# Turning the routed tiles of two expert stages on VectorE instead of TensorE

## The chip, the cores and the metric

The kernel runs as one program on one core of a Trainium2 chip. The metric is device microseconds of one execution; lower is better. Engines are named as the profile names them: PE is TensorE (matmul; PEld its weight load), DVE is VectorE, ACT is ScalarE, POOL is GpSimd, SP is SyncE, which here only issues DMA transfers.

## The reference, cut to what matters

Two decoder layers over x of 8 x 512 x 256 float32. Each layer has self-attention, cross-attention and a mixture of experts, each behind a layer norm and added to x. The change touches the two mixtures of experts:

```python
def _L0_ffn_ref(x, router_w, router_b, w1, b1, w2, b2):      # 8 experts, top 2, hidden 512
    probs = softmax(x @ router_w + router_b)
    topk_p, topk_i = top_k(probs, 2)                          # shares made to sum to 1
    for e in range(8):
        w = sum(where(topk_i == e, topk_p, 0))
        out += w * (relu(x @ w1[e] + b1[e]) @ w2[e] + b2[e])

def _L1_ffn_ref(x, gate_w, wg, wu, wd, sg, su, sd):           # 8 experts, top 2, hidden 688
    scores = softmax(x @ gate_w.T)                            # top 2, shares made to sum to 1
    y = sum over e of cw[e] * ((silu(x @ wg[e]) * (x @ wu[e])) @ wd[e])
    y = y + (silu(x @ sg) * (x @ su)) @ sd                    # shared expert, for every row
```

## The kernel before, in words

x stays in SBUF as 32 tiles of 128 rows by 256 columns. In both expert stages the normed rows are scattered by POOL (indirect DMA) into a DRAM buffer `slots_x`, where each expert's rows stand together in tiles of 128. There are up to 71 such routed tiles (`SLOT_TILES`). A stage then takes the routed tiles in order, each with its expert's weights, and the results go back to DRAM, from where a later indirect DMA gathers each row's two results, which DVE adds to x with their shares.

A projection contracts over x's 256 columns, so a tile that was fetched as rows (`xin`, 128 rows on partitions) has to be turned into columns (`xT`, two halves `k` of 128 columns on partitions, `KT = 2`). Before, PE does this: `turn_x` issues two matmuls with the identity into the PSUM bank `xt_ps`, and DVE copies the bank into `xT` (`keep_x`).

The order of the work is written out by hand, each engine's own list in a step per tile, with semaphores between them. In step i:

- SP (lines 1522 to 1562, and 1906 to 1920): in the first stage it waits for `y_kept` of tile i-2, stores that tile, and then fetches tile i+4 into one of four buffers; in the second stage it fetches tile i+2 into one of two buffers and then stores tile i-2. A fetch waits until the tile that had the buffer before was turned (`x_turned`).
- PE (1587 to 1625, and 1977 to 2010): up-projection of tile i (line 1603: 16 matmuls; line 1995: 44 in the second stage), the turn of tile i+1 (lines 1567 and 1963), down-projection of tile i-2 (lines 1613 and 2005).
- DVE (1724 to 1745, and 2117 to 2140): copy of the turned tile i+1 into `xT` (1681, 2057), eviction of the result of tile i-2 (1737, 2131), and then the bias addition to h of tile i (1741), or the products of gate and up (2076 to 2079).
- ACT: in the first stage a copy of the expert's first weights into one of two buffers (1646) and the relu of tile i-1 (1649); in the second stage silu (2030 to 2033), and copies of gate and up weights into a ring of three slots (2025).

The expert of each tile is known only at run time: every four tiles an engine reads a word that holds the next experts (`load_experts`). The first stage's steps 28 and on up to the last run in a hardware loop of four tiles.

The second stage has 16 of the 32 own tiles of the shared expert ahead of the routed ones and 16 behind (`FRONT = 16`). These are made by DVE from x in SBUF, and meanwhile SP loads the weights of all experts (`load`, 1884 to 1893: six experts at once, the last two behind the rows that POOL scatters) and POOL scatters the routed rows (1939). The first routed tile needs all expert weights (`loaded`, `late_loaded`) and all rows placed. The first stage's expert weights are loaded long before, in the first attention stage (`load_weights`, 1759 to 1762).

Of the kernel before, what the change touches and what calls it, by code (L numbers as in the profile page):

```python
# [13 lines left out]
P = 128  # L14
# [1479 lines left out]


def l0_experts(nc, io, g, w1, w2, b1, b2, w1_of, loaded, biases, late, routing):

# [4 lines left out]
    with ExitStack() as ctx:  # L1502
        sb = lambda name, shape, dt=F32: ctx.enter_context(nc.sbuf_tensor("e0_" + name, shape, dt))
        sem = lambda name: g.stage_semaphore("e0_" + name)
        ps = lambda name, shape: ctx.enter_context(nc.psum_tensor("e0_" + name, shape, F32))
        xt_ps, h_ps, y_ps = ps("xt_ps", [P, BANK]), ps("h_ps", [P, 2, BANK]), ps("y_ps", [P, 2, BANK])
        late.norm.psum = ps("late_bank", [P, KT, BANK])
# [8 lines left out]
        x_in = [sem(f"x_in{j}") for j in range(AHEAD)]  # L1516
        x_turned, x_kept, h_done, h_kept, hT_kept, w1_here = (sem(n) for n in ("x_turned", "x_kept", "h_done", "h_kept", "hT_kept", "w1_here"))
# [3 lines left out]
        rows_y = g.slots_y.rearrange("(i p) d -> i p d", p=P)  # L1521

        @block.sync
        def _(sp):
# [37 lines left out]
        def _(pe):  # L1562
            def turn_x(i, j, place):
                pe.wait_ge(x_in[place], (i - place) * (16 // AHEAD) + 16)
                after(pe, x_kept, i)
                for k in range(KT):
                    last = pe.transpose(xt_ps[:, k * P:(k + 1) * P], xin[:, place, k * P:(k + 1) * P], g.ident[:, :])
                last.then_inc(x_turned, 1)

            turn_x(0, 0, 0)  # L1570
            pe.wait_ge(loaded, 16 * 2 * E)

# [18 lines left out]
            def steps(i, place, u, kind):  # L1591
# [5 lines left out]
                if kind or i < N:  # L1597
# [31 lines left out]
        def _(act):  # L1629
            act.wait_ge(loaded, 16 * 2 * E)  # L1630

# [45 lines left out]
        def _(dve):  # L1677
            def keep_x(i, j):
# [4 lines left out]
            keep_x(0, 0)  # L1683
            dve.wait_ge(biases, 32)

# [39 lines left out]
            def steps(i, place, u, kind):  # L1725
# [5 lines left out]
                if kind or i + 1 < N:  # L1731
                    keep_x(i + 1, 1 - j)
                if kind or 2 <= i:
# [14 lines left out]
def l0(nc, io, g):  # L1748

    F = io["L0_ffn_w1"].shape[2]  # L1750
    with ExitStack() as ctx:
# [46 lines left out]
def l1_ffn(nc, io, g, out, own):  # L1798
# [20 lines left out]
    with ExitStack() as ctx:  # L1819
# [35 lines left out]
        block = ctx.enter_context(nc.Block())  # L1855
        rows_x = g.slots_x.rearrange("(i p) d -> i p d", p=P)
        rows_y = g.slots_y.rearrange("(i p) d -> i p d", p=P)

# [19 lines left out]
        def _(sp):  # L1878
# [5 lines left out]
            def load(e, done, rows=None):  # L1884
                behind = lambda n: None if rows is None else rows + 2 * n
                after_rows(behind(0))
                sp.dma_start(wgu[:, e, :, 0, :], io["L1_ffn_wg"][e].rearrange("(k p) f -> p k f", p=P)).then_inc(done, 16)
                after_rows(behind(1))
                sp.dma_start(wgu[:, e, :, 1, :], io["L1_ffn_wu"][e].rearrange("(k p) f -> p k f", p=P)).then_inc(done, 16)
                after_rows(behind(2))  # L1890
# [60 lines left out]
        def _(pe):  # L1951
            experts = []

            def turn_x(i, j, own):
                if own:
                    pe.wait_ge(own_rows, own_no(i) + 1)
                else:
                    pe.wait_ge(x_in[j], (i - FRONT - j) * 8 + 16)
                after(pe, x_kept, i)
                if isinstance(i, int) and i == COUNT_AT + 2:  # L1960
                    pe.wait_ge(counts_kept, 1)
# [10 lines left out]

            pe.wait_ge(ready, 2)
            turn_x(0, 0, True)
            pe.wait_ge(own_loaded, 16 * 5)

            def steps(i, place, u, looped):
                j = place % 2
                if place == 0 and (looped or FRONT <= i < BACK + 2):
                    if not looped and i == FRONT:  # L1980
                        pe.wait_ge(r.placed, 2)
                        pe.wait_ge(loaded, 16 * 4 * (E - LATE))
                        pe.wait_ge(late_loaded, 16 * 4 * LATE)
# [28 lines left out]
        def _(act):  # L2012
# [22 lines left out]
            def steps(i, place, u, looped):  # L2035
                j = place % 2
                sorted_tile = looped or FRONT <= i < BACK
                if place == 0 and sorted_tile:
                    if not looped and i == FRONT:
                        act.wait_ge(r.placed, 2)  # L2040
                        act.wait_ge(loaded, 16 * 4 * (E - LATE))
                        act.wait_ge(late_loaded, 16 * 4 * LATE)
                    experts[:] = load_experts(act, g, u - FRONT_GROUPS)
# [9 lines left out]
        def _(dve):  # L2053
            def keep_x(i, j):
                dve.wait_ge(x_turned, i + 1)
                after(dve, up_done, UNITS * (i - 1))
                dve.tensor_copy(xT[:, j, :], xt_ps[:, 0:D]).then_inc(x_kept, 1)  # L2057

# [3 lines left out]
            def make_own(i, j):  # L2062

                after(dve, x_turned, i - 1)
                normed(x_at(i, j), own_no(i)).then_inc(own_rows, 1)
# [48 lines left out]
            make_own(1, 1)  # L2114
            keep_x(0, 0)

            def steps(i, place, u, looped):
# [3 lines left out]
                if looped or i + 1 < N:  # L2121
                    keep_x(i + 1, 1 - j)
                if looped or 2 <= i:
# [983 lines left out]
```

## Time and profile before

| | |
|---|---|
| median of 3 runs | 2336.68 us (2334.37 to 2342.86) |
| the profiled execution | 2334.51 us, span 2332.8 us |
| PE busy | 2144.3 us, 92% of the span |
| PE weight load busy | 1751.7 us, 75% |
| DVE busy | 1134.1 us, 49% |
| ACT busy | 974.3 us, 42% |
| POOL busy | 660.4 us, 28% |
| mean granted clock of PE | 0.954 of full speed |

The first expert stage lies between about 494 and 788 us, the second between about 1506 us and the end. The span runs from the first to the last instruction; the execution's own time also holds what lies around it. A busy PE is not PE at its peak, as matmuls are pipelined and their ends are modelled; from start to start is what an instruction costs there.

### The profile page before, as it was taken

The page shows a single profiled execution, that of the slowest core. Times are in us where ns is not written, and L with a number is a line of the kernel's source. Part 1 is how long each engine was busy: PE and PEld are TensorE (multiplying, and loading weights), DVE is VectorE, ACT ScalarE, POOL GpSimd, SP SyncE. Part 2 cuts the span into 40 slices and gives each one's busy share as a digit, 9 for nine tenths or more (in the row PEclk, how much of TensorE's full clock was granted, in tenths as well). Part 3 has the DMA queues.
Part 4 walks back from the last instruction along what each step waited for, and adds up shares of the span by engine and source line. Part 5 has one row for each costly group of instructions (what it writes and reads, how often), then busy time and mean ns, then how long its engine had stood idle before and what let it go on. Part 6 is the DMA issues. An engine that isn't in the chain of part 4 may idle for free. (4 is left out here: it accounts for less than half of the span.)

```text
span 2332.8 us, 41875 instructions
## 1 busy us (share of the span) xinstructions
PE 2144.3 (92%) x13788; PEld 1751.7 (75%) x13789; DVE 1134.1 (49%) x3298; ACT 974.3 (42%) x1907; POOL 660.4 (28%) x889
## 2 busy tenths in 40 slices
PE   7997888779999789999999699889999999999998
PEld 5764555568999556666665477789899999999997
DVE  4543787655333477777765255254222222222245
ACT  2221554433444345555554223301455555555310
POOL 1111768743601234444422122127000000000063
PEclk9998999879999869999998799799999999999999
DMA  9940000123222322222221100155111111011043
GB/s 309 386 159 1 1 1 35 48 74 116 71 67 88 82 92 92 92 92 92 92 75 38 57 4 4 57 194 175 37 33 34 34 33 36 31 36 31 27 116 100
DMA packets 153119, 183.46 MB, mean 79 GB/s; under 512 B 27602, under 2 KB 121362, under 8 KB 152850
## 3 DMA queue, kind: packets, MB, share of 16 engines
q1 hardware_dynamic: 137730, 145.34, 19.2%
q0 software_dynamic: 12288, 33.57, 4.7%
q10 hardware_dynamic: 2960, 2.75, 0.5%
q8 instruction: 78, 1.28, 0.2%
q14 instruction: 63, 0.52, 0.1%
HBM read 73.34 MB, written 74.19 MB: 63 GB/s over the span
## 5 line engine op out<-in xcount | busy, mean ns | idle before, releaser
L2549 DVE CUSTOM_DVE_ANT_0 a_s_ps<-a_s_ps,a_causal 128x512 f32<-128x512 f32 (+3 forms) x512 | 241.9, 511 | 123.9 <-PE a_s_ps L2339 122.1
L2472 ACT ACTIVATE a_prob<-a_st_ps 128x512 f32<-128x512 f32 (+1 forms) x384 | 196.9, 526 | 204.6 <-PE a_st_ps L2355 198.3
L1995 PE MATMUL e_up_ps<-e_xT,e_ring 128*128 128x128 f32 x2272 | 276.7, 275 | 0.0
L1995 PEld LDWEIGHTS e_up_ps<-e_xT,e_ring 128*128 128x128 f32 x2272 | 270.6, 192 | 3.7
L1947 POOL DMA_INDIRECT e_wgu<-slots_y,slot x64 | 60.8, 950 | 621.1 <-DMA slots_y<-e_y 576.8
L2030 ACT ACTIVATE e_hT<-e_up_ps 128x512 f32<-128x512 f32 x103 | 61.5, 597 | 370.5 <-PE e_y_ps L2005 363.1
L2025 ACT ACTIVATE e_ring<-e_wgu 128x512 f32 (+2 forms) x355 | 180.8, 531 | 77.8 <-PE e_up_ps L1995 75.9
L2005 PE MATMUL e_y_ps<-e_wd,e_hT 128*128 x852 | 195.7, 379 | 0.0
L2355 PE MATMUL a_st_ps<-rf_qs,a_ks 128*128 128x512 f32 (+3 forms) x512 | 180.4, 396 | 4.1 <-DMA rf_qs<-a_m_lo 2.5
L2339 PE MATMUL a_s_ps<-a_ks,rf_qs 68*128 68x512 f32 (+3 forms) x512 | 160.0, 357 | 23.1 <-DVE a_most L2549 21.7
L2263 POOL TENSOR_SCALAR_AFFINE_SELECT a_prob<-a_prob 128x256 f32<-128x256 f32 x256 | 98.0, 407 | 291.3 <-ACT a_prob L2472 291.1
L2057 DVE COPY e_xT<-e_xt_ps 128x256 f32<-128x256 f32 x103 | 43.7, 424 | 279.6 <-PE e_xt_ps L1963 279.4
L1995 PEld LDWEIGHTS e_up_ps<-e_xT,own_gu 128*128 128x128 f32 x1408 | 166.1, 196 | 11.2 <-DVE e_xT L2057 8.9
L1995 PE MATMUL e_up_ps<-e_xT,own_gu 128*128 128x128 f32 x1408 | 167.3, 280 | 7.8 <-DVE e_xT L2057 7.8
L2005 PEld LDWEIGHTS e_y_ps<-e_wd,e_hT 128*128 128x128 f32 x852 | 156.3, 190 | 18.3
L1603 PEld LDWEIGHTS e_h_ps<-e_xT,e_spare 128*128 128x128 f32 x1136 | 139.5, 196 | 14.4 <-DVE e_xT L1681 6.3
L1603 PE MATMUL e_h_ps<-e_xT,e_spare 128*128 128x128 f32 x1136 | 143.7, 281 | 5.3 <-DVE e_xT L1681 3.6
L2339 PEld LDWEIGHTS a_s_ps<-a_ks,rf_qs 68*128 68x128 f32 x512 | 103.4, 204 | 54.1 <-DVE a_most L2549 41.2
L2355 PEld LDWEIGHTS a_st_ps<-rf_qs,a_ks 128*128 128x128 f32 x512 | 95.9, 202 | 56.6 <-ACT a_prob L2472 26.7
L1613 PE MATMUL e_y_ps<-e_w,e_hT 128*128 x568 | 134.3, 380 | 0.0
L1995 PE MATMUL e_up_ps<-e_xT,e_rows 128*128 128x128 f32 x852 | 118.3, 275 | 0.0
L1649 ACT ACTIVATE e_hT<-e_hT 128x512 f32<-128x512 f32 x71 | 44.8, 631 | 163.1 <-DVE e_hT L1741 163.1
(453 smaller groups left out, 4036.0 us busy)
## 6 DMA issues: line engine op xcount, KB each, us to landing
slots_x<-zero_row SPq DMA_DIRECT2D x4, 8448.0 KB, 50.0
e_xin<-slots_x SPq DMA_DIRECT2D x142, 128.0 KB, 2.0
rf_qs<-late_w SPq DMA_DIRECT2D x128, 128.0 KB, 2.4
a_ks<-late_w SPq DMA_DIRECT2D x120, 128.0 KB, 2.4
slots_x<-e_y SPq DMA_DIRECT2D x71, 128.0 KB, 1.7
slots_y<-e_y SPq DMA_DIRECT2D x71, 128.0 KB, 1.7
e_wgu<-in_L_ffn_wg SPq DMA_DIRECT2D x8, 688.0 KB, 9.8
e_wgu<-in_L_ffn_wu SPq DMA_DIRECT2D x8, 688.0 KB, 11.0
```

The source lines that it names most:

```text
L1603: last = pe.matmul(h_ps[:, j, c * P:(c + 1) * P], w1_of[:, j, k, c * P:(c + 1) * P], xT[:, j, k * P:(k + 1) * P], start=k == 0, stop=k == ...
L1613: last = pe.matmul(y_ps[:, j, 0:D], hT[:, j, c * P:(c + 1) * P], w2[:, e, c, :], start=c == 0, stop=c == C - 1)
L1947: pool.indirect_dma_start(fetched_rows[place // 4][:, place % 4, c, :], None, g.slots_y, bass.IndirectOffsetOnAxis(ap=g.slot[:, t, c:c + 1 ...
L1995: last = pe.matmul(up_ps[:, j, bank, (first + n) * P:(first + n + 1) * P], weights, xT[:, j, k * P:(k + 1) * P], start=k == 0, stop=k == K ...
L2005: last = pe.matmul(y_ps[:, 0:D], hT[:, j, c * P:(c + 1) * P], down[:, c, :], start=c == 0, stop=c == C - 1)
L2025: act.activation(slot_of(unit)[:, :, to:to + n], wgu[:, e, :, half_, at:at + n], ACT.Copy).then_inc(copied, 1)
L2030: act.activation(hT[:, j, 0:BANK], up_ps[:, j, 0, :], ACT.Silu).then_inc(gated, 1)
L2263: below = lambda two: pool.affine_select(out=two, in_=two, compare_op=ALU.is_ge, fill=0.0, base=0, pattern=[[0, 2], [1, P]], channel_multi ...
L2339: last = pe.matmul(s_ps[:, u % 2, off:off + (t + 1) * P], qs[0:ROW_M, head, t * P:(t + 1) * P], ks[0:ROW_M, head, 0:(t + 1) * P], start=Tr ...
L2355: last = pe.matmul(st_ps[:, u % 2, off:off + S - t * P], ks[:, head, t * P:(t + 1) * P], qs[:, head, t * P:], start=True, stop=True)
L2472: act.activation(prob[:, n % 2, u // 3, (u % 3) * BANK:(u % 3) * BANK + cols], st_ps[:, u % 2, 0:cols], ACT.Exp).then_inc(exp_done, 1)
L2549: last = dve.tensor_tensor_reduce(s_ps[:, u % 2, off:off + cols], s_ps[:, u % 2, off:off + cols], causal[:, S - cols:], 1.0, -3.0e38, ALU. ...
```

## The change

Routed tiles of both stages are turned by DVE, in one instruction that transposes 32 x 32 blocks, within 32 partitions. Since that crosses no border of 32 partitions, the rest of the turn is done by the fetch and by the order of rows and columns:

- The fetch reads a tile in pieces of 64 columns (256 bytes), as four column blocks n of 128 rows. Block n goes to partitions 32n to 32n+31, four rows to a partition.
- DVE's transposition then gives in partition 32n+c, half k, the column 64n+32k+c of x, for the rows in the order t, r: place 32t+r holds row 4r+t.
- The weights of the first projections (`w1`, `wg`, `wu`) are loaded in the same order of columns, by one transfer for each half k instead of one for both.
- The store of a result tile puts the rows back into their order (`rows_back`, and `rows_y` in the second stage).

The own tiles of the second stage are still turned on PE, with their rows and the shared expert's weights as before. The second stage's fetch waits for `x_kept`, DVE's turn, and for `x_turned` only in its first two tiles. `x_turned` counts own tiles alone, and `make_own` waits accordingly. In the first stage `xt_ps` and `x_turned` are gone. The diff, cut to its core:

```diff
+SQUARE = 32
+QUADS = P // SQUARE
+def turned_blocks(dve, columns, rows):
+    return dve.transpose(columns.rearrange("p (k t r) -> p t k r", k=KT, t=QUADS),
+                         rows.rearrange("p (t k c) -> p t k c", t=QUADS, k=KT))
 # first stage, SP
-        rows_x = g.slots_x.rearrange("(i p) d -> i p d", p=P)
+        blocks_x = g.slots_x.rearrange("(i p) (n e) -> i n p e", p=P, n=QUADS)
+        rows_back = g.slots_x.rearrange("(i r t) d -> i t r d", t=QUADS, r=SQUARE)
-                after(sp, x_turned, i - AHEAD + 1)
-                sp.dma_start(xin[:, place, :], rows_x[tile_row(i)]).then_inc(x_in[place], 16)
+                after(sp, x_kept, i - AHEAD + 1)
+                sp.dma_start(xin[:, place, :], blocks_x[tile_row(i)]).then_inc(x_in[place], 16)
-                    sp.dma_start(rows_x[tile_row(i - 2)], y[:, j, :]).then_inc(y_out[j], 16)
+                    sp.dma_start(rows_back[tile_row(i - 2)], y[:, j, :]).then_inc(y_out[j], 16)
 # first stage, PE: turn_x and its two calls are gone
-                if kind or i + 1 < N:
-                    turn_x(i + 1, 1 - j, (place + 1) % AHEAD)
 # first stage, DVE
-                dve.wait_ge(x_turned, i + 1)
+                dve.wait_ge(x_in[place], (i - place) * (16 // AHEAD) + 16)
                 after(dve, h_done, i - 1)
-                dve.tensor_copy(xT[:, j, :], xt_ps[:, 0:D]).then_inc(x_kept, 1)
+                turned_blocks(dve, xT[:, j, :], xin[:, place, :]).then_inc(x_kept, 1)
 # weights of the first stage
-                sp.dma_start(w1[:, e], io["L0_ffn_w1"][e].rearrange("(k p) f -> p k f", p=P)).then_inc(loaded, 16)
+                for k in range(KT):
+                    sp.dma_start(w1[:, e, k], io["L0_ffn_w1"][e].rearrange("(n k c) f -> k n c f", k=KT, c=SQUARE)[k]).then_inc(loaded, 16)
 # second stage, SP
+        blocks_x = g.slots_x.rearrange("(i p) (n e) -> i n p e", p=P, n=QUADS)
+        rows_y = g.slots_y.rearrange("(i r t) d -> i t r d", t=QUADS, r=SQUARE)
-                sp.dma_start(wgu[:, e, :, 0, :], io["L1_ffn_wg"][e].rearrange("(k p) f -> p k f", p=P)).then_inc(done, 16)
+                for k in range(KT):
+                    sp.dma_start(wgu[:, e, k, 0, :], io["L1_ffn_wg"][e].rearrange("(n k c) f -> k n c f", k=KT, c=SQUARE)[k]).then_inc(done, 16)
...
-                after(sp, x_turned, i - 1 + FRONT)
-                sp.dma_start(xin[:, j, :], rows_x[i]).then_inc(x_in[j], 16)
+                if isinstance(i, int) and i < 2:
+                    sp.wait_ge(x_turned, FRONT - 1 + i)
+                else:
+                    sp.wait_ge(x_kept, i - 1 + FRONT)
+                sp.dma_start(xin[:, j, :], blocks_x[i]).then_inc(x_in[j], 16)
 # second stage, PE
-                if looped or i + 1 < N:
-                    turn_x(i + 1, 1 - j, is_own(i + 1, looped))
+                if not looped and i + 1 < N and is_own(i + 1, looped):
+                    turn_x(i + 1, 1 - j)
 # second stage, DVE
+                if own:
+                    dve.wait_ge(x_turned, own_no(i) + 1)
+                else:
+                    dve.wait_ge(x_in[j], (i - FRONT - j) * 8 + 16)
                 after(dve, up_done, UNITS * (i - 1))
+                if own:
+                    dve.tensor_copy(xT[:, j, :], xt_ps[:, 0:D]).then_inc(x_kept, 1)
+                else:
+                    turned_blocks(dve, xT[:, j, :], xin[:, j, :]).then_inc(x_kept, 1)
```

## Rows read from the trace of the kernel before

**Rows 1.** Stretches: us, busy PE, PEld, DVE, ACT, POOL (instructions), PEclk, DMA share, GB/s.

```profile
494.00:614.00 120.00, 112.04 (x758) 103.69 (x759) 55.16 (x176) 47.60 (x64) 51.28 (x64) 0.95 0.34 106
614.00:752.00 138.00, 136.32 (x936) 125.83 (x935) 52.62 (x108) 57.70 (x73) 25.91 (x20) 1.00 0.24 75
1508.00:1541.00 33.00, 31.94 (x230) 30.74 (x231) 16.22 (x44) 3.88 (x12) 0.00 (x0) 0.91 1.05 376
1641.00:2196.00 555.00, 554.29 (x4138) 531.29 (x4139) 145.09 (x359) 310.51 (x708) 0.00 (x0) 0.99 0.11 33
```

**Rows 2.** Chain that ended last, share of the span by line.

```profile
PE e_up_ps L1995 21%; PE e_y_ps L2005 11%; PE e_xt_ps L1963 1%; POOL slots_x L1939 1%; DMA slots_x<-e_rows,slot 0%; DVE x_rows L2109 0%; DMA e_xin<-slots_x 0%; DVE e_hT L2076 0%; ACT e_hT L2030 0%; DVE e_wgu L1303 0%; DVE e_xT L2057 0%; DVE e_hT L2079 0%; DVE e_wgu L1264 0%; DVE e_wgu L1318 0%; DVE e_hT L2078 0%
```

**Rows 3.** Timeline of PE, second stage: start us, us, engine line op, tiles.

```profile
1906.86 0.38 PE L1963 MATMUL e_xt_ps<-ident,e_xin 128*128 128x128 f32 x2
1907.08 2.76 PE L2005 MATMUL e_y_ps<-e_wd,e_hT 128*128 x12
...
1914.58 0.38 PE L1963 MATMUL e_xt_ps<-ident,e_xin 128*128 128x128 f32 x2
```

**Rows 4.** Timeline of all engines, first stage's loop; in brackets idle before and releaser.

```profile
703.40 1.95 PE L1603 MATMUL e_h_ps<-e_xT,e_spare 128*128 128x128 f32 x16
...
704.20 0.68 DVE L1741 TENSOR_TENSOR e_hT<-e_h_ps,e_b 128x512 f32<-128x512 f32 x1
...
706.19 1.06 ACT L1646 ACTIVATE e_spare<-late_w 128x1024 f32 x1 [0.65 <-issue]
...
707.48 2.05 PE L1603 MATMUL e_h_ps<-e_xT,e_spare 128*128 128x128 f32 x16 [0.19 <-ACT e_spare L1646]
...
711.31 1.95 PE L1603 MATMUL e_h_ps<-e_xT,e_spare 128*128 128x128 f32 x16
...
715.04 1.95 PE L1603 MATMUL e_h_ps<-e_xT,e_spare 128*128 128x128 f32 x16
```

**Rows 5.** Timeline of PE, start of the first stage.

```profile
496.74 0.69 PE L1567 MATMUL e_xt_ps<-ident,e_xin 128*128 128x128 f32 x2 [8.02 <-DMA e_xin<-slots_x]
497.94 3.78 PE L1603 MATMUL e_h_ps<-e_xT,e_spare 128*128 128x128 f32 x16 [0.52 <-DVE e_xT L1681]
501.52 0.63 PE L1567 MATMUL e_xt_ps<-ident,e_xin 128*128 128x128 f32 x2
502.67 3.78 PE L1603 MATMUL e_h_ps<-e_xT,e_spare 128*128 128x128 f32 x16 [0.52 <-DVE e_xT L1681]
```

**Rows 6.** Groups by line: count, busy us, mean ns, idle before and releasers.

```profile
L1681 DVE COPY e_xT<-e_xt_ps 128x256 f32<-128x256 f32 x71 | 30.1, 424 | 67.6 <-PE e_xt_ps L1567 66.4 <-DVE share L665 0.7 <-issue 0.3
```

**Rows 7.** DMA issues: out<-in, queue, count, KB each, median us to landing.

```profile
e_xin<-slots_x SPq DMA_DIRECT2D x142, 128.0 KB, 2.0
```

**Rows 8.** DMA queues in 4.2:5.8, 620:760, 45:60 and 1508:1640: packets, MB, share.

```profile
q1 hardware_dynamic: 588, 0.13, 38.2%
q10 hardware_dynamic: 559, 0.13, 37.5%
...
q1 hardware_dynamic: 10512, 9.57, 21.4%
...
q1 hardware_dynamic: 5111, 5.67, 107.9%
...
q0 software_dynamic: 3072, 8.39, 17.7%
```

**Rows 9.** Timeline of PE, start of the second stage, and its first routed tile.

```profile
1508.00 7.92 PE L1995 MATMUL e_up_ps<-e_xT,own_gu 128*128 128x128 f32 x44 [0.61 <-DVE e_xT L2057]
...
1632.48 5.07 PE L1995 MATMUL e_up_ps<-e_xT,own_gu 128*128 128x128 f32 x44
1641.71 0.69 PE L1963 MATMUL e_xt_ps<-ident,e_xin 128*128 128x128 f32 x2 [4.16 <-DMA e_xin<-slots_x]
1642.19 5.11 PE L2005 MATMUL e_y_ps<-own_d,e_hT 128*128 128x256 f32 x12
1647.14 1.05 PE L1995 MATMUL e_up_ps<-e_xT,e_ring 128*128 128x128 f32 x8
```

More of the change, by code:

```diff
@@ L1516, in l0_experts @@
         x_in = [sem(f"x_in{j}") for j in range(AHEAD)]
-        x_turned, x_kept, h_done, h_kept, hT_kept, w1_here = (sem(n) for n in ("x_turned", "x_kept", "h_done", "h_kept", "hT_kept", "w1_here"))
+        x_kept, h_done, h_kept, hT_kept, w1_here = (sem(n) for n in ("x_kept", "h_done", "h_kept", "hT_kept", "w1_here"))
         y_done, y_kept, y_out = sem("y_done"), sem("y_kept"), [sem(f"y_out{j}") for j in range(2)]
         block = ctx.enter_context(nc.Block())
-        rows_x = g.slots_x.rearrange("(i p) d -> i p d", p=P)
-        rows_y = g.slots_y.rearrange("(i p) d -> i p d", p=P)
+        blocks_x = g.slots_x.rearrange("(i p) (n e) -> i n p e", p=P, n=QUADS)
+        rows_back = g.slots_x.rearrange("(i r t) d -> i t r d", t=QUADS, r=SQUARE)
         @block.sync
@@ L1562, in _ @@
         def _(pe):
[L1563 to L1571, printed above, removed]
+            pe.wait_ge(loaded, 16 * 3 * E)
             def turn_routed(k):
@@ L1629, in _ @@
         def _(act):
-            act.wait_ge(loaded, 16 * 2 * E)
+            act.wait_ge(loaded, 16 * 3 * E)
             def keep_routed(k):
@@ L1677, in _, with keep_x @@
         def _(dve):
-            def keep_x(i, j):
-                dve.wait_ge(x_turned, i + 1)
+            def keep_x(i, j, place):
+                dve.wait_ge(x_in[place], (i - place) * (16 // AHEAD) + 16)
                 after(dve, h_done, i - 1)
-                dve.tensor_copy(xT[:, j, :], xt_ps[:, 0:D]).then_inc(x_kept, 1)
-            keep_x(0, 0)
+                turned_blocks(dve, xT[:, j, :], xin[:, place, :]).then_inc(x_kept, 1)
+            keep_x(0, 0, 0)
             dve.wait_ge(biases, 32)
@@ L1731, in steps @@
                 if kind or i + 1 < N:
-                    keep_x(i + 1, 1 - j)
+                    keep_x(i + 1, 1 - j, (place + 1) % AHEAD)
                 if kind or 2 <= i:
@@ L1886, in load @@
                 after_rows(behind(0))
-                sp.dma_start(wgu[:, e, :, 0, :], io["L1_ffn_wg"][e].rearrange("(k p) f -> p k f", p=P)).then_inc(done, 16)
+                for k in range(KT):
+                    sp.dma_start(wgu[:, e, k, 0, :], io["L1_ffn_wg"][e].rearrange("(n k c) f -> k n c f", k=KT, c=SQUARE)[k]).then_inc(done, 16)
                 after_rows(behind(1))
-                sp.dma_start(wgu[:, e, :, 1, :], io["L1_ffn_wu"][e].rearrange("(k p) f -> p k f", p=P)).then_inc(done, 16)
+                for k in range(KT):
+                    sp.dma_start(wgu[:, e, k, 1, :], io["L1_ffn_wu"][e].rearrange("(n k c) f -> k n c f", k=KT, c=SQUARE)[k]).then_inc(done, 16)
                 after_rows(behind(2))
@@ L1952, in _, with turn_x @@
             experts = []
[L1954 to L1958, printed above, removed]
+            def turn_x(i, j):
+                pe.wait_ge(own_rows, own_no(i) + 1)
                 after(pe, x_kept, i)
-                if isinstance(i, int) and i == COUNT_AT + 2:
+                if i == COUNT_AT + 2:
                     pe.wait_ge(counts_kept, 1)
@@ L1973, in _ @@
             pe.wait_ge(ready, 2)
-            turn_x(0, 0, True)
+            turn_x(0, 0)
             pe.wait_ge(own_loaded, 16 * 5)
@@ L1981, in steps @@
                         pe.wait_ge(r.placed, 2)
-                        pe.wait_ge(loaded, 16 * 4 * (E - LATE))
-                        pe.wait_ge(late_loaded, 16 * 4 * LATE)
+                        pe.wait_ge(loaded, 16 * 6 * (E - LATE))
+                        pe.wait_ge(late_loaded, 16 * 6 * LATE)
                     experts[:] = load_experts(pe, g, u - FRONT_GROUPS)
@@ L2040, in steps @@
                         act.wait_ge(r.placed, 2)
[L2041 to L2042 removed]
+                        act.wait_ge(loaded, 16 * 6 * (E - LATE))
+                        act.wait_ge(late_loaded, 16 * 6 * LATE)
                     experts[:] = load_experts(act, g, u - FRONT_GROUPS)
@@ L2053, in _, with keep_x @@
         def _(dve):
-            def keep_x(i, j):
-                dve.wait_ge(x_turned, i + 1)
+            def keep_x(i, j, own):
+                if own:
+                    dve.wait_ge(x_turned, own_no(i) + 1)
+                else:
+                    dve.wait_ge(x_in[j], (i - FRONT - j) * 8 + 16)
                 after(dve, up_done, UNITS * (i - 1))
-                dve.tensor_copy(xT[:, j, :], xt_ps[:, 0:D]).then_inc(x_kept, 1)
+                if own:
+                    dve.tensor_copy(xT[:, j, :], xt_ps[:, 0:D]).then_inc(x_kept, 1)
+                else:
+                    turned_blocks(dve, xT[:, j, :], xin[:, j, :]).then_inc(x_kept, 1)
             def normed(to, t):
@@ L2062, in make_own @@
             def make_own(i, j):
-                after(dve, x_turned, i - 1)
+                if i - 2 >= FRONT and not is_own(i - 2, False):
+                    dve.wait_ge(x_kept, i - 1)
+                else:
+                    after(dve, x_turned, own_no(i) - 1)
                 normed(x_at(i, j), own_no(i)).then_inc(own_rows, 1)
@@ L2114, in _ @@
             make_own(1, 1)
-            keep_x(0, 0)
+            keep_x(0, 0, True)
             def steps(i, place, u, looped):
```

6 lines of the change are left out of this document (2 added, 4 removed).

## The prediction

> **What bounds the kernel now.** I read the busy times of the stages first, because a change in one stage is worth what that stage waits for. In the first expert stage (494 to 752 us) and the second (1641 to 2196 us) TensorE is busy nearly all the time, while VectorE is busy 38 to 46% and 26% of it [rows 1]. The chain of waits agrees for the second stage: what ends last runs through the up-projections and down-projections on PE, 32% of the span, and 1% through the turning of x on line 1963 [rows 2].
>
> Then I read the order of time, as a mean says nothing of issue. In a routed tile of the second stage the two turning matmuls start at 1906.86 and the next down-projection at 1907.08, so they hold PE for 0.22 us, though each is recorded as 272 ns or more [rows 3]. The tile period is 1914.58 - 1906.86 = 7.72 us.
>
> In the first stage's loop the period is 711.31 - 707.48 = 3.83 us after the loop boundary and 707.48 - 703.40 = 4.08 us across it. At the boundary PE waits for ScalarE: DVE adds bias to h at 704.20, ACT does the relu behind it and then its weight copy at 706.19, which ends at 707.25; PE starts at 707.48 [rows 4]. That chain doesn't pass through the turn. The tiles between take 3.73 us (715.04 - 711.31), so four take 3 x 3.73 + 4.08 + 0.1 = 15.4 us.
>
> **The change part by part.** *The turn leaves PE.* Second stage: 71 routed tiles x 0.22 = 15.6 us [rows 3], all on the path since PE is at 99.9% there [rows 1]. What is late next is still PE. First stage: the same 0.22, but not at the loop boundaries (ACT's chain keeps its 4.08; about 10 of them) and not behind the stretches where another engine or SP is late; about 48 of 71 tiles give it, 10.5 us. At the stage's start three tiles have no down-projection to hide the turn and the copy: PE starts the turn at 496.74 and the projection only at 497.94, then again 501.52 to 502.67 [rows 5]. DVE now turns ahead, which gives 0.7 for the first and 1.15 for each of the next two: 3 us. Sum for the first stage: 13.5 us.
>
> *The transposition on DVE* replaces a copy of 0.42 us of the same 128x256 elements [rows 6]. No row shows one. Between half a copy, 0.2, and twice the 128x512 addition of 0.68, 1.4 [rows 4], I take 0.4, the copy's own, which moves as many elements. It needs no PE result, only the landed tile and a free xT buffer, so it sits right behind DVE's previous work, where DVE idles (3.84 x 62% = 2.4 us in a tile of the first stage [rows 1], more in the second): any price up to 2.4 us costs nothing. Behind it on DVE wait the y eviction and h of the tile, and behind those the relu and SP's store; as x is fetched four tiles ahead (two in the second stage) it isn't late unless DMA falls behind. SP's fetch now waits for DVE's turn instead of PE's, which comes earlier, so the store queued behind it on SP loses nothing.
>
> *The transfers.* A fetch was 128 packets of 1 KB over 16 engines, landing in 2.0 us [rows 7]; it becomes 512 pieces of 256 B. A store keeps 1 KB rows but its DRAM side has four as the outermost count, as the fetch and the new weight loads have (QUADS). No row of before shows a large transfer of that shape, so I bound it: spread over all sixteen engines, or over four. Prices: in the start-up loads of 64 columns, 588 + 559 packets took (38.2 + 37.5)% x 16 x 1.6 us = 19.4 us, 17 ns each; in the first stage 9.57 MB in 1 KB packets took 21.4% x 16 x 140 = 479 us, 51 ns each; at saturation the shares add to 107.9%, so an engine really moves some 8% faster than these sums [rows 8].
> - Sixteen engines: 32 x 17 + 8 x 51 = 1.0 us of an engine per tile, hidden at either period.
> - Four engines: 128 x 17 + 32 x 51 = 3.8 us, with the 8% 3.5 us. In the second stage's 7.5 us it is hidden. In the first stage the loop would now average (3 x 3.51 + 4.08 + 0.1) / 4 = 3.68 us, so DMA is just at the bound.
>
> I take four, since the pieces are dealt out along that count in the code and column block n goes to partitions 32n to 32n+31 alone; a share of one piece per engine is the natural cut. The Trainium skill (DMA: Bandwidth & Descriptors, section Why a DMA increments its semaphore by 16 and not by 1) says that a transfer runs on the largest number up to 16 that divides both sides' slowest dimensions, and its rules for kernel authors warn of an outermost dimension under 16. By that rule the sum is the four-engine one, against the 1.0 us of sixteen; no row here shows it for these shapes.
>
> First stage on four engines: 13.5 less 1.8 for the first tile (128 x 17 - 8 x 51 ns longer moving), less 1.2 for the last store before the stage's end (32 instead of 8 x 51), less an estimated 2.5 for crossings with scatter and loads around 550 us: 8 us gained.
>
> *The weight loads.* Eight more issues in the first attention stage, beside DMA that is saturated there and wanted only at 494 us: nothing. In the second stage the gate and up weights of eight experts become 32 transfers of 128 x 2752 B = 352 KB. At 376 GB/s over 16 engines (the window from 1508 in [rows 1]) four engines give 94 GB/s, 3.75 us each. Per engine: six early experts 24 x 3.75 + 6 x 704 KB / 376 GB/s = 101 us; two late ones 33.7; the row scatter 17.7% of 132 us = 23.4 [rows 8]. All of it stands ahead of the first fetch in these engines: 1508 + 158 = 1666 at the worst, 1650 if packing gains a tenth; I take 1658. SP's 16 extra issues (0.4 us each) lie in that backlog.
>
> Before, the first tile was turned at 1641.71 and the next up-projection started at 1647.14, after a down-projection that took 5.11 us behind 4.16 us of idle [rows 9] against 2.76 in a running tile [rows 3]. Now that down-projection runs straight after 1637.4, still at speed, and PE then waits for weights (1658), tile (+2) and transposition (+0.4): up-projection at 1660.5, and 3 us longer as after an idle stretch (7.92 against 5.07 us [rows 9]). That is 1663.5 - 1647.1 = 16.4 us lost. On sixteen engines the same steps give 1641.7 + 0.5 = 1642.2: 4.9 us gained.
>
> **Sum.** Four engines: -8 - 15.6 + 16.4 = -7 us. The profiled execution took 2334.5 (span 2332.8), 2.2 under the median of the three runs: 2327.5, as a median 2329.7; I say 2330.
>
> **The rivals.**
> - *All sixteen engines serve the new transfers.* Then -13.5 - 15.6 - 4.9 = -34, as a median 2302. For it: transfers with 128 outermost on one side do spread, and SBUF's side still has 128. Against it: the DRAM side's four.
> - *The fetches become the bound of the first stage* (slower). Same four engines, but a 256-byte piece costs 20 ns instead of 17, as the fetch reads DRAM beside stores, whose 51 ns need no packing gain: 128 x 20 + 32 x 51 = 4.2 us per tile, x 71 = 298 plus 16 us for scatter and loads = 314 us against the 294 us that the stage takes (494 to 788): +20, and with the second stage's +1, 2358. It decides from 128 a + 1.6 = 3.68, a = 16 ns, which is so near 17 that only the packing gain holds it off. A prefetch of four tiles can't help against a rate.
> - *The transposition is dear.* Above 2.4 us on DVE the first stage follows DVE; from 1.46 us of other work per tile, 3 us would give 4.5 a tile, x 71 = 317 plus 10 of start-up against 294: +33, 2370. No row is near it.
>
> **How the numbers follow.** Four engines with DMA just hidden: 0.5, 2330 (2316 to 2343). Sixteen: 0.2, 2302. DMA bound: 0.26, 2358. Dear transposition or another loss: 0.04. The range reaches both neighbours: 2302 to 2358. About 0.5%, 11.7 us, is what a measurement tells from no change, so faster means under 2325. Faster: 0.2 and a third of the first case, 0.36. Slower, over 2348: 0.22 of the DMA-bound case and 0.04: 0.26. Same: 0.38.
>
> **What would show it.** Right: no PE rows in e_xt_ps for routed tiles, period 7.50 in the second stage; fetch landing near 4 us in place of 2.0; weight loads landing 20 us and more after issue; PE idle ahead of the first routed tile until about 1660, waiting for DMA. The DMA-bound case shows DVE waiting for xin in most tiles of the first stage, at an even period of 4 us or more. Sixteen engines show landings near 2.2 us and the first routed up-projection by 1643. It would be wrong if DVE's rows exceed 1 us, or if the weights hold the routed tiles back much longer than 1666.

## The result, and the profile after

The changed kernel takes 2358.31 us (median of 10 runs, 2351.09 to 2368.78) against 2338.1 us (10 runs, 2327.64 to 2343.14): 1.0095 times as long, 95% interval 1.0072 to 1.0118. The forecast was 2330 us, with no change as its likeliest class; the kernel is slower, by 0.3 us more than the range allowed. The profiled execution took 2358.01 us, its span is 2356.3.

To see where the 23.5 us between the two spans lie, I cut each span at PE's first and last up-projection of the first expert stage, its first own up-projection of the second, and its first and last routed one:

| us | to the first stage | first stage | up to the second | own tiles | routed tiles | rest |
|---|---|---|---|---|---|---|
| before | 497.9 | 279.7 | 730.4 | 139.1 | 544.9 | 140.8 |
| after | 507.0 | 295.6 | 723.6 | 156.7 | 532.6 | 140.8 |
| difference | +9.1 | +15.9 | -6.8 | +17.6 | -12.3 | 0 |

The first and third column (+9.1, -6.8) hold nothing that the changed routed tiles touch except loads, and they scatter between executions: over the runs below the first lies between 495.3 and 511.0, with old and new loads alike, the third between 723.6 and 734.0. PE's mean granted clock goes with them: over the first column it was 0.94 of full speed before and 0.91 after (PE busy 418.5 and 426.2 us), over the third 0.92 and 0.93 (647.4 and 636.8 us). From 20 to 130 us, where the first stage's loads lie, it was 1.00 in both, and PE was busy 107.7 us in both. Three columns are the change's: +15.9, +17.6 and -12.3, together +21.2.

The routed tiles of the second stage, in PE's timeline of the changed kernel (start us, us, engine, line, operation, tiles, count; in brackets the idle time before and what ended it):

```profile
1659.68 1.46 PE L2008 MATMUL e_y_ps<-own_d,e_hT 128*128 128x256 f32 x6
1682.89 3.78 PE L1998 MATMUL e_up_ps<-e_xT,e_ring 128*128 128x128 f32 x16 [21.75 <-DVE e_xT L1502]
...
1900.91 2.76 PE L2008 MATMUL e_y_ps<-e_wd,e_hT 128*128 x12
...
1908.42 2.76 PE L2008 MATMUL e_y_ps<-e_wd,e_hT 128*128 x12
```

No turn stands between the down-projections any more, and the period is 1908.42 - 1900.91 = 7.51 us where [rows 3] had 7.72. Ahead of the first one PE idles 21.75 us, where [rows 9] had 4.16. SP's timeline shows how late the loads run: the last one is issued at 1667.26 and holds SP for 3 us (those from 1590 us on hold it 2.3 to 6.1 us each); only then come the fetches.

```profile
1667.26 3.06 SPq L1895 DMA_DIRECT2D e_wd<-in_L_ffn_wd  x1
1670.49 9.85 SPq L1912 DMA_DIRECT2D e_xin<-slots_x  x2
```

ACT, which copies the first expert's weights, starts when the last load has landed, and DVE when the tile has:

```profile
1681.56 1.15 ACT L2028 ACTIVATE e_ring<-e_wgu 128x512 f32 x2 [26.92 <-DMA e_wd<-in_L_ffn_wd]
1682.39 0.45 DVE L1502 STREAM_TRANSPOSE e_xT<-e_xin 128x256 f32<-128x256 f32 x1 [26.82 <-DMA e_xin<-slots_x]
```

The first own up-projection starts at 1526.2, so the weights come 155.4 us behind it, and the tile 0.8 us behind the weights.

The group of the new instruction on DVE (count, busy us, mean ns, idle before it and what ended it) answers to [rows 6]:

```profile
L1502 DVE STREAM_TRANSPOSE e_xT<-e_xin 128x256 f32<-128x256 f32 x142 | 62.4, 439 | 111.2 <-DMA e_xin<-slots_x 109.4 <-issue 0.9 <-DVE share L665 0.8
```

It takes 439 ns against the copy's 424. Nearly all of DVE's idle time before it ends with a landed fetch. In the first stage's loop, 640 to 770 us, DVE waits so in almost every tile (waits: total us, times, longest):

```profile
DVE e_xT L1502 <- DMA e_xin<-slots_x: 43.5, 32, 1.9
DVE e_y L1737 <- DMA slots_x<-e_y: 36.8, 32, 1.5
```

That is the mark I had named for fetches that bind by their rate. But a wait for a landing doesn't say whether the transfer was slow or began late. The queue that issues it does. SP's timeline in the loop of the kernel before:

```profile
697.71 0.35 SPq L1545 DMA_DIRECT2D slots_x<-e_y  x1
698.98 0.34 SPq L1531 DMA_DIRECT2D e_xin<-slots_x  x1
701.34 0.35 SPq L1545 DMA_DIRECT2D slots_x<-e_y  x1
```

with its one large wait from 640 to 770 us (waits of the queue):

```profile
SPq L1527 <- DVE e_y L1737: 45.0, 34, 1.6
```

In the changed kernel the view of SP's waits has no row for those 130 us. Its timeline:

```profile
696.69 0.64 SPq L1555 DMA_DIRECT2D slots_x<-e_y  x1
698.70 0.64 SPq L1541 DMA_DIRECT2D e_xin<-slots_x  x1
700.57 0.63 SPq L1555 DMA_DIRECT2D slots_x<-e_y  x1
702.72 0.64 SPq L1541 DMA_DIRECT2D e_xin<-slots_x  x1
704.91 0.66 SPq L1555 DMA_DIRECT2D slots_x<-e_y  x1
```

Before, SP waited 45.0 / 34 = 1.3 us per tile for DVE's eviction of y, so its own work was 3.84 - 1.3 = 2.5 us. After, each issue holds it 0.64 us instead of 0.35, and the step behind is longer too: from the end of a store to the next fetch 1.37 us (697.33 to 698.70) against 0.92, from the end of a fetch to the next store 1.2 to 1.55. A tile costs SP (704.91 - 696.69) / 2 = 4.1 us; over the loop it is 4.0, and that is the loop's period. By these rows SP has become the bound of the first stage.

The four engines are a second suspect. That there are four shows in the trace's record of the semaphores: in the loop (640 to 760 us) a fetch or a store changes its semaphore 16 times before and 5 times after, once 0.38 us after the issue's record ends and four times as data lands. The last of these comes 4.1 us after the start of a fetch's issue (2.0 before) and 3.5 us after that of a store (1.7 before), medians. The queue's row for 640 to 740 us (packets, MB, share of 16 engines' time) reads

```profile
q1 hardware_dynamic: 16037, 6.51, 24.3%
```

and 24.3% of sixteen engines is 97% of four.

### The profile page after: what moved, and what is told of

It reads as the page before. It is cut to its first block and busy times, and to the rows that moved or that the text cites. A ratio compares the mean times of both kernels' runs of the same rounds, so it can differ in the third digit from the quotient of the medians.

```text
span 2356.3 us, 41108 instructions
## 1 busy us (share of the span) xinstructions
PE 2118.4 (90%) x13504; PEld 1718.9 (73%) x13505; DVE 1130.1 (48%) x3298; ACT 973.9 (41%) x1907; POOL 660.0 (28%) x889
## 5 line engine op out<-in xcount | busy, mean ns | idle before, releaser
L2143 DVE COPY e_y<-e_y_ps 128x256 f32<-128x256 f32 x71 | 30.1, 424 | 361.6 <-PE e_y_ps L2008 361.6
L2351 PE MATMUL a_s_ps<-a_ks,rf_qs 68*128 68x512 f32 (+3 forms) x512 | 157.8, 353 | 23.5 <-DVE a_most L2561 21.1
```

Source lines behind the costliest of these rows:

```text
L2351: last = pe.matmul(s_ps[:, u % 2, off:off + (t + 1) * P], qs[0:ROW_M, head, t * P:(t + 1) * P], ks[0:ROW_M, head, 0:(t + 1) * P], start=Tr ...
```

## The experiments

Each stage is measured as in the table above: "stage" is the first expert stage, "own" the distance from the first own to the first routed up-projection. Each ratio is to the kernel before as it ran beside that run (medians 2334.67 to 2338.48 us).

| run | median us | ratio to before, 95% | stage | own | routed |
|---|---|---|---|---|---|
| e1_loads2 | 2342.01 | 1.0008 [0.9985, 1.0030] | 297.7 | 135.7 | 531.3 |
| e3_fetch4 | 2480.36 | 1.0612 [1.0576, 1.0648] | 417.5 | 154.5 | 532.0 |
| e4_fetch4_nat | 2349.40 | 1.0043 [1.0017, 1.0068] | 289.3 | 156.4 | 531.1 |
| e5_all | 2329.78 | 0.9951 [0.9932, 0.9970] | 291.2 | 134.4 | 531.4 |
| e6_act_store | 2400.81 | 1.0267 [1.0237, 1.0297] | 332.2 | 157.7 | 532.2 |
| e7_all_act | 2330.84 | 0.9964 [0.9945, 0.9982] | 288.9 | 134.4 | 529.7 |
| e8_store_shape | 2371.63 | 1.0143 [1.0114, 1.0172] | 305.2 | 154.7 | 531.9 |
| e9_before_act | 2353.45 | 1.0079 [1.0050, 1.0108] | 295.0 | 138.4 | 545.0 |
| e10_static | 2336.31 | 0.9999 [0.9978, 1.0021] | 270.3 | 155.4 | 531.7 |
| e11_all_static | 2301.82 | 0.9859 [0.9821, 0.9897] | 267.4 | 134.9 | 531.3 |
| e12_packed | 2309.30 | 0.9881 [0.9861, 0.9901] | 271.1 | 135.2 | 531.4 |
| e13_before_packed | 2340.44 | 1.0005 [0.9988, 1.0022] | 280.2 | 139.0 | 544.9 |

**The weight loads alone.**

```diff
-                for k in range(KT):
-                    sp.dma_start(wgu[:, e, k, 0, :], io["L1_ffn_wg"][e].rearrange("(n k c) f -> k n c f", k=KT, c=SQUARE)[k]).then_inc(done, 16)
+                for n in range(QUADS):
+                    sp.dma_start(wgu[n * SQUARE:(n + 1) * SQUARE, e, :, 0, :],
+                                 io["L1_ffn_wg"][e].rearrange("(n k c) f -> n c k f", k=KT, c=SQUARE)[n]).then_inc(done, 16)
```

> Only the weight loads of the second expert stage (gate and up) are cut otherwise: four transfers per matrix, each for one block of 32 partitions and both halves k, instead of two whose outermost count is 4. Same bytes, same order, 10 instead of 6 transfers per expert. Theory A (a transfer with an outermost count of 4 is carried by four of the 16 DMA engines, and its time is theirs): the first routed up-projection comes 139 to 142 us after the first own up-projection (156.68 us in the changed kernel, 139.14 before), and the kernel takes 2338 to 2342 us. Rival B (what costs is the number of transfers that SyncE issues): the distance stays at 156 us or grows, 2358 us or more. Rival C (the shape of the pieces costs, on whichever engine): no change, 2355 to 2361 us.

Measured: 2342 us, 16 less; "own" 135.7, 21 less than the changed kernel and 3 less than before, a little below theory A's 139 to 142. PE's timeline at the entry:

```profile
1663.68 2.76 PE L2010 MATMUL e_y_ps<-own_d,e_hT 128*128 128x256 f32 x12
1669.23 3.68 PE L2000 MATMUL e_up_ps<-e_xT,e_ring 128*128 128x128 f32 x16 [2.80 <-DVE e_xT L1502]
```

The idle time of 21.75 us is down to 2.80. The stretches with the loads (us, busy PE, PEld, DVE, ACT, POOL, granted clock, DMA share, GB/s), here for the first six experts, and in the changed kernel for the same 45 us and for all of its loads:

```profile
1535.00:1580.00 45.00, 43.94 (x323) 42.09 (x322) 23.23 (x67) 4.79 (x15) 0.00 (x0) 0.95 1.07 240
```

```profile
1530.00:1575.00 45.00, 42.27 (x316) 40.10 (x316) 25.58 (x74) 5.70 (x18) 1.05 (x1) 0.98 0.42 130
1530.00:1660.00 130.00, 119.83 (x886) 114.34 (x886) 60.60 (x167) 13.91 (x45) 61.59 (x64) 0.97 0.52 176
```

The sixteen engines are full, where they were more than half idle (1.07 against 0.42). So the loss at the second stage's entry is that of loads with an outermost count of four, as predicted. Rivals B and C fall: the pieces are still 2752 B, and SP issues ten transfers per expert instead of six, yet the kernel is faster.

**The fetch, and fetch with store.** In e3 only the fetch is split, by column block; in e4 the rows also keep their own order, so that both sides of a fetch read 32 x 4 x 64 and the store is one 128 x 256 on both sides again.

```diff
-                sp.dma_start(xin[:, place, :], blocks_x[tile_row(i)]).then_inc(x_in[place], 16)
+                source = blocks_x[tile_row(i)]
+                for n in range(QUADS):
+                    sp.dma_start(xin[n * SQUARE:(n + 1) * SQUARE, place, :], source[n]).then_inc(x_in[place], 16)
 # e4 further
-        blocks_x = g.slots_x.rearrange("(i p) (n e) -> i n p e", p=P, n=QUADS)
-        rows_back = g.slots_x.rearrange("(i r t) d -> i t r d", t=QUADS, r=SQUARE)
+        blocks_x = g.slots_x.rearrange("(i t r) (n e) -> i n r t e", t=QUADS, r=SQUARE, n=QUADS)
+        rows_back = g.slots_x.rearrange("(i p) d -> i p d", p=P)
```

> Only the fetch of routed tiles is cut otherwise, in both expert stages: one transfer per column block (32 partitions, 128 pieces of 256 B) instead of one for all four, rows dealt as in the changed kernel, stores as there. Theory A (four engines per transfer): the fetch no longer binds the first stage; four tiles of its loop take 15.0 us or less instead of 16.2, the kernel gets 6 to 12 us faster, 2346 to 2352 us. Rival B (SyncE's issue): four issues of 0.65 us and a store make 3.3 us and more per tile, the loop stays at 16 us or gets longer, 2358 to 2370 us. Rival C (256 B pieces are dear on whichever engines): the loop stays at 16.2 us, 2355 to 2361 us.

> The fetch in four transfers as in the run before, but with the rows of a tile in their own order, so that the store is again one transfer with 128 as its outermost count, as in the kernel before. Theory A: the store's 1.6 us on each of four engines goes too; first stage as with the fetch alone or up to 4 us better, 2342 to 2350 us. Rival B: 2358 to 2370 us. Rival C: as the fetch alone.

Measured: e3 takes 122 us more than the changed kernel, far beyond every theory; e4 takes 9 less. SP's timeline, e3:

```profile
696.86 0.68 SPq L1557 DMA_DIRECT2D slots_x<-e_y  x1
698.95 2.88 SPq L1543 DMA_DIRECT2D e_xin<-slots_x  x4
703.08 0.67 SPq L1557 DMA_DIRECT2D slots_x<-e_y  x1
```

and e4:

```profile
696.64 0.37 SPq L1557 DMA_DIRECT2D slots_x<-e_y  x1
697.85 1.82 SPq L1543 DMA_DIRECT2D e_xin<-slots_x  x4
700.87 0.38 SPq L1557 DMA_DIRECT2D slots_x<-e_y  x1
702.17 1.82 SPq L1543 DMA_DIRECT2D e_xin<-slots_x  x4
```

The same four fetches of 128 pieces hold SP 2.88 us in e3 and 1.82 in e4, 0.72 and 0.45 us each. In e3 one side is counted 128 x 64 and the other 32 x 4 x 64; in e4 both 32 x 4 x 64. A tile costs SP 5.9 us in e3 (417.5 / 71) and 4.0 in e4 (from store to store 3.93, where the loop turns 4.23), and each is the stage's pace. e4's time lies in theory A's range, but not its mark: four tiles take 16.0 us, where A had 15.0 or less. Splitting the transfer over more engines didn't help by itself: theory A fell for the first stage, and the issue (rival B) is what decides, though B's own forecast, that any split is worse, fell with e4.

**All together.** e4 with the weight loads of e1, and those of w1 likewise.

> All together: the fetch in four transfers with rows in their own order, the store in one with 128 outermost, and the weight loads of both stages (w1 of the first too) in four transfers of 32 partitions. Theory A: the gain of the weight loads (17 to 20 us) and that of fetch and store (6 to 16 us) add up: 2322 to 2335 us, below the kernel before. Rival B: 2350 us or more. Rival C: 2350 to 2361 us.

Measured: 2330 us, below the kernel before. The two gains about add (16 + 9 against 28.5). But the stage still takes 291 us, 11 more than before, on transfers that are all spread: SP's 4.0 us a tile remain.

**Relieving SP by ScalarE.** The first stage's stores move to ACT's queue, in the changed kernel (e6), in e5 (e7) and in the kernel before (e9).

```diff
+            def store(i, j):
+                act.wait_ge(y_kept, i + 1)
+                word = g.tile_rows[0:1, i:i + 1] if isinstance(i, int) else g.tile_rows[0:1, bass.ds(i, 1)]
+                row = act.value_load(word, min_val=0, max_val=E * EXPERT_TILES + E - 1)
+                act.dma_start(rows_back[row], y[:, j, :]).then_inc(y_out[j], 16)
...
+                if kind or 3 <= i:
+                    store(i - 3, 1 - j)
```

> The changed kernel with one edit: the first expert stage's stores are issued by ScalarE's queue, behind the ReLU of the next tile, instead of SyncE's; the transfers themselves stay as they are (fetch and store counted 4 x 128 x 64 and 4 x 32 x 256 on their DRAM side). Theory S (SyncE's own issuing bounds the first stage: from 640 to 770 us it waits for nothing in the changed kernel, a store and a fetch take it 4.0 us, where before it waited 1.3 us of every 3.84): SyncE needs some 2 us a tile, the first stage from its first to its last up-projection takes 279 to 287 us (295.6 in the changed kernel, 279.7 before), the kernel 2342 to 2350 us. Rival F (the four DMA engines bound it: 128 pieces at 18 ns and 32 at 46 ns are 3.8 us a tile and engine): the stage stays at 292 us or more, 2354 to 2361 us. Rival L (ScalarE's own chain at the loop's end, 1.1 us of wait per four tiles, bounds it): the stage gets longer, 2362 us or more.

> The version with all transfers counted alike on both sides and on 16 engines (fetch in four transfers, rows in their own order, weights by blocks of 32 partitions: 2330 us), and the first stage's stores on ScalarE's queue as in the run before. Theory S: SyncE issues four transfers of 0.45 us and reads one row number a tile, some 2.7 us of 3.7; the stage falls from 291 to 272 to 280 us, the kernel to 2311 to 2320 us. Rival L (ScalarE's chain at the loop's end): the stage stays at 288 us or more, 2326 us or more.

> The kernel before, with the first stage's stores on ScalarE's queue and nothing else. It tells whether that move is worth something by itself. Theory S: SyncE had 1.3 us of slack a tile and TensorE was the bound, so nothing: 2334 to 2343 us, first stage 279 to 282 us. Rival L (ScalarE's chain has no room for another issue): 2345 us or more. Rival G (the move itself makes the stage faster): below 2332 us.

Measured: e6 2401, e7 2331 and e9 2353 us. Rival L (ScalarE becomes the bound) in all three: even the kernel before loses 15 us in the stage. SP does get free (in e7 it waits 42 us in the loop's 130), but ACT can't take the load, as its waits in 640 to 770 us in e6 show:

```profile
ACT e_spare L1649 <- DVE e_y L1743: 16.4, 6, 2.7
ACT e_spare L1649 <- issue: 14.9, 13, 1.6
```

The weight copy `e_spare`, for which PE waits, stands behind the store and its row number. These runs couldn't tell S from F, since they put a new bound in the place of the old.

**The shape of a transfer, on sixteen engines.** e4 with a store counted otherwise on its DRAM side. It leaves the rows of each result tile in another order, so the values downstream are not the kernel's.

```diff
-        rows_back = g.slots_x.rearrange("(i p) d -> i p d", p=P)
+        rows_back = g.slots_x.rearrange("(i b a) d -> i a b d", a=16, b=P // 16)
```

> The version with only fetch and store cut otherwise (2349 us), with the first stage's store counted otherwise on its DRAM side: 16 x 8 rows against 128 partitions, which puts the rows of each tile back in another order, so the values downstream differ; the counts of tiles stay. Outermost counts 16 and 128, so 16 engines carry it. Theory S with the shape as its cause (a transfer whose two sides are counted differently costs SyncE more, whatever the engines): the store's issue goes from 0.37 to 0.65 us and the step behind it from 0.8 to 1.4 us, a tile from 3.93 to some 4.85 us, the first stage from 289 to 340 to 355 us, the kernel 2400 to 2415 us. Rival F (only the number of engines matters): no change, 2343 to 2356 us.

Measured: the stage takes 305.2 us, 15.9 more than e4, or 0.22 per tile; the forecast by S was three to four times that. SP:

```profile
693.65 0.57 SPq L1557 DMA_DIRECT2D slots_x<-e_y  x1
695.06 1.83 SPq L1543 DMA_DIRECT2D e_xin<-slots_x  x4
```

The issue takes 0.57 instead of 0.37 us, but the step behind it stays at 0.92 (e4: 0.92; medians of 640 to 770 us). So the shape explains 0.20 of a store's price. The rest of what the changed kernel's store costs, 0.07 more in the issue and 0.5 behind it (1.44 against 0.92), comes with the count of four: e3, with that store and a fetch on sixteen engines, has the same step, 1.43. The Trainium skill (DMA: Bandwidth & Descriptors, section Why a DMA increments its semaphore by 16 and not by 1) says that the issuing sequencer itself writes the increments of the engines that a transfer doesn't use. The trace agrees: the one update that comes ahead of the data, 0.38 us after the issue's record ends, falls into the step that got longer. That this write is the whole 0.5 us is not shown, as no run takes it away alone.

**A read less on SP.** e10 is the changed kernel, e11 is e5, each with the first stage's stores sent to tiles of another DRAM tensor in running order, so that SP reads no row number for them. What this leaves out is the result: the rows that the next stages read are not the experts' outputs.

```diff
-        rows_back = g.slots_x.rearrange("(i r t) d -> i t r d", t=QUADS, r=SQUARE)
+        rows_back = g.slots_y.rearrange("(i r t) d -> i t r d", t=QUADS, r=SQUARE)
...
-                    sp.dma_start(rows_back[tile_row(i - 2)], y[:, j, :]).then_inc(y_out[j], 16)
+                    sp.dma_start(rows_back[i - 2], y[:, j, :]).then_inc(y_out[j], 16)
```

> The changed kernel, whose first stage's stores go to the tiles of the other slot tensor in running order, so that SyncE reads no row number ahead of them; their transfers (4 x 32 x 256 against 128 x 256, four engines) stay as they are. The rows that the next stages read are then not the experts' outputs: the values downstream differ. It takes work from SyncE alone, where moving the stores to ScalarE also loaded ScalarE. Theory S (SyncE's issuing bounds the first stage of the changed kernel): its store and fetch fall from 4.0 to some 3.4 us, the stage from 295.6 to 279 to 286 us, the kernel to 2340 to 2349 us. Rival F (the four engines bound it): the stage stays at 292 us or more, 2353 to 2361 us.

> The same edit in the version with all transfers on 16 engines and counted alike (2330 us): the values downstream differ as in the run before. Theory S: SyncE's 3.9 us a tile (four fetch transfers of 0.45 us, a store of 0.37, two row numbers) fall to 3.3 to 3.4, the stage from 291 to 272 to 281 us, the kernel to 2311 to 2320 us. Rival L (ScalarE's chain where the loop turns, a wait of 1.1 us per four tiles, bounds it by itself): the stage stays at 287 us or more, 2325 to 2334 us.

Measured: the stage falls from 295.6 to 270.3 us and from 291.2 to 267.4, more than theory S had asked. The transfers of e10 are those of the changed kernel, on the same engines; its queue row for 640 to 740 us:

```profile
q1 hardware_dynamic: 18104, 7.30, 26.8%
```

PE's loop:

```profile
695.82 2.05 PE L1605 MATMUL e_h_ps<-e_xT,e_spare 128*128 128x128 f32 x16 [0.48 <-ACT e_spare L1646]
...
699.43 1.95 PE L1605 MATMUL e_h_ps<-e_xT,e_spare 128*128 128x128 f32 x16
...
702.94 1.95 PE L1605 MATMUL e_h_ps<-e_xT,e_spare 128*128 128x128 f32 x16
```

And SP's wait from 640 to 770 us is back:

```profile
SPq L1555 <- DVE e_y L1737: 8.4, 13, 1.2
```

The same engines now carry 107% of four, at a period of 3.51 us between loop boundaries: 97% was not their limit. Rival F is out; the changed kernel's first stage was bound by SP. They are probably near it, though: e10's stores, of the same shape, hold SP 0.6 to 1.7 us each instead of 0.64, and from 640 to 740 us its queue had no packet under way for 3% of the time, where it was 10% in the changed kernel.

The read that is gone was worth 0.52 us: from the end of a fetch to the next store 0.31 us in e11 against 0.82 in e5 (medians of 640 to 770 us). The Trainium skill (DMA: Bandwidth & Descriptors, section Latency and other measured facts) gives `tensor_load` a floor of about 600 ns; whether SP's read of a word in SBUF is that instruction no run shows, and here the measured 0.52 decides. The stage gains less than that, (291.2 - 267.4) / 71 = 0.34 us a tile, as another bound comes first: from 640 to 740 us PE is busy 96.4 us in e11 against 92.6 in e5, and SP waits for DVE's eviction again.

**A version without that read that leaves nothing out.** VectorE packs two row numbers into one word per tile, and SP takes them apart.

```diff
+            def both_rows(i):
+                word = g.pairs[0:1, i - 2:i - 1] if isinstance(i, int) else g.pairs[0:1, bass.ds(i - 2, 1)]
+                pair = sp.value_load(word, min_val=0, max_val=PAIR * PAIR - 1)
+                return pair // PAIR, pair % PAIR
```

> The version with all transfers on 16 engines and counted alike (2330 us), in which SyncE reads one word per tile that holds both row numbers, that of the tile to store and that of the tile to fetch, and takes it apart by a division and a remainder; VectorE packs the words once. Nothing is left out. Theory S (SyncE's work per tile is the bound, and a read of a row number is 0.5 us of it): 3.9 us a tile fall to some 3.4, the first stage from 291 to 267 to 276 us, the kernel to 2300 to 2312 us, as in the run that dropped the store's read. Rival R (the division costs SyncE what the read did): the stage stays at 285 us or more, 2322 us or more.

> The kernel before with the same packed words and nothing else. Theory S: TensorE was the bound of its first stage and SyncE waited 1.3 us a tile, so nothing is gained: stage 278 to 281 us, 2333 to 2342 us. Rival G (fewer reads help any version): 2328 us or less.

Measured: e12 takes 2309.3 us, 0.9881 times the kernel before, with the stage at 271.1; the same words in the kernel before are worth nothing (1.0005), since there SP had slack. e12 stores into the same tensor as the kernel before and keeps the gain of e11 (271.1 against 267.4), so the other tensor isn't needed for it. SP's timeline of e12:

```profile
697.59 0.38 SPq L1572 DMA_DIRECT2D slots_x<-e_y  x1
698.27 1.83 SPq L1556 DMA_DIRECT2D e_xin<-slots_x  x4
701.43 0.38 SPq L1572 DMA_DIRECT2D slots_x<-e_y  x1
702.11 1.84 SPq L1556 DMA_DIRECT2D e_xin<-slots_x  x4
```

From the store to the fetch there are now 0.30 us instead of 0.92 in e5 (medians), as the fetch's own read is gone; the one read left costs, with the division, 0.08 us more than the store's did. So the turn on DVE does pay, 28 us, once its transfers are spread over all engines and SP keeps pace.

## Why the prediction was wrong

- *The turn leaves PE in the second stage: right.* 0.22 us a tile; the period is 7.51 us, and the routed tiles take 12.3 us less with the cold start of about 3 us in them.
- *The transposition, 0.4 us, hidden: right.* 439 ns, and DVE waits ahead of it.
- *The weight loads of the second stage on four engines: the mechanism right, the term 4 us short.* Predicted was a first routed up-projection 13.4 us later and 3 us slower by its cold start; it comes 17.6 us later. The mis-sized part is the loads: the forecast had them done 150 us after the first own up-projection, and ACT starts on the weights after 155.4. The tile behind them came 0.8 us later, where the forecast had 2, and the transposition took 0.45. e1 takes the loss away.
- *The first attention stage's loads, "nothing": nothing against it.* SP is held by them until 76.6 us instead of 43.9, but PE's work from 20 to 130 us takes the same 107.7 us. The later start of the first expert stage goes with the granted clock behind that stretch.
- *The first stage, "8 us gained": the step that failed.* It came out 15.9 us longer. Its terms for PE and for the engines' load were near: the start lost 1.1 us from the first fetch to the first up-projection (4.55 against 3.44), as 1.8 - 0.7 had it, and the four engines were indeed loaded to 97%, "just at the bound", without binding. With the store's read gone and the same four engines, e10's stage is 9.4 us shorter than before (270.3 against 279.7), about the 8 us forecast. What was missing is SP. The prediction gave SP's issues the price they had before (0.4 us, and only where it counted extra ones, in the second stage) and wrote that the store queued behind the fetch "loses nothing". It never set SP's 2.5 us of work against the 3.84 us of the tile. With the dealt pieces that work is 4.0 us: per transfer some 0.3 us more in the issue and 0.4 to 0.5 behind it, twice a tile, 1.5 us. What PE gave (3.51 us a tile in e10, where it was 3.73) went into waits for late fetches, and SP, without slack, could no longer make up for the late stage's transfers that it issues in between: PE's stall behind them at 569 us is 7.98 + 1.20 us, against 1.61 + 2.06 before. Of the 28 us between the sum's -7 and the table's +21.2, 24 lie in this stage.
- *The slow rival* (fetches bind, 2358 us) met the time and the signs that I had named for it, DVE waiting for xin in most tiles at an even 4 us, but not the cause: the pieces on four engines were not the limit, as e10 shows. That its 2358 us is the measured time is luck.
- *The rival of sixteen engines* (2302 us) is about what e12 (2309) and e11 (2302) reach; it needs the issue cured as well, as e5 (2330) shows.

## What to carry to other kernels

An issuing queue is an engine with a time per tile of its own: add up its issues, its reads of indices and the steps between them, and set that against the period before a transfer's shape is changed. A wait for a landed transfer is read together with the timeline of the queue that issued it, as late and slow look alike at the receiver. Where rows are dealt to partitions, cut the transfer so that both sides have the same counts and an outermost count that sixteen divides, even at four issues in place of one.

## What the runs showed of the hardware

- An issue's time on SP depends on the transfer's shape at equal bytes. A 128 KB store took 0.35 to 0.38 us with both sides 128 x 256, 0.57 with 16 x 8 x 256 on one side, and 0.64 with 4 x 32 x 256, which also lengthened the step behind it by 0.5 us. A 32 KB fetch in 128 pieces, with the step to the next one, took 0.45 us with both sides counted alike (e4) and 0.72 with 128 x 64 against 32 x 4 x 64 (e3).
- A transfer with an outermost count of four changed its semaphore 5 times instead of 16 and landed later: a 128 KB fetch 4.1 us after the start of its issue instead of 2.0, a store 3.5 instead of 1.7.
- A read of a row number cost SP more than an issue: without the store's read the step from fetch to store shrinks by 0.52 us (e11), without the fetch's read that from store to fetch by 0.62 (e12), while a spread issue of 128 KB takes 0.37.
- Four engines, by the queue's rows, carried at least 107% of what four engines' time holds (e10). In the records packets overlap: from 640 to 740 us five or more were under way for 44% of the time.
- The transposition of 128 x 256 float32 in blocks of 32 x 32 took DVE 439 ns, against 424 for a copy of the same tile from PSUM.
